# Moving the residual product behind the transposes of the gathered rows in a graph attention kernel

**Trace summary.** One profiled execution on the slowest core, in us unless ns is written; L12 is line 12 of the kernel. 1 busy time (PEld: TensorE's weight loads), 2 busy tenths in 40 slices (PEclk: granted clock), 3 DMA queues, 4 the chain that ended last, 5 costly groups with the idle time before them and its releaser, 6 DMA issues.

```text
span 1956.1 us, 104253 instructions
## 1 busy us (share of the span) xinstructions
PE 1870.5 (96%) x42794; PEld 1353.7 (69%) x42794; DVE 1582.5 (81%) x4288; ACT 1086.2 (56%) x2378; POOL 1299.7 (66%) x1269
## 2 busy tenths in 40 slices
PE   2899999999999999999999999999999999999996
PEld 1677777677767767776676777677677767777774
DVE  7888888788878878887887888788788878888873
ACT  1756555555655555565565566556556656555650
POOL 4776677577667667666666666666666666677661
PEclk9999999999999999999999999999999999999999
DMA  4466666566666666666666667666666766666652
GB/s 155 155 230 229 223 220 233 196 220 233 226 200 223 227 211 215 230 230 204 218 219 208 230 226 231 214 226 230 203 229 226 230 203 223 229 221 228 224 192 105
DMA packets 153598, 419.44 MB, mean 214 GB/s; under 512 B 23311, under 2 KB 32412, under 8 KB 153090
## 3 DMA queue, kind: packets, MB, share of 16 engines
q1 hardware_dynamic: 131826, 334.19, 48.7%
q0 software_dynamic: 21264, 78.31, 15.1%
HBM read 282.21 MB, written 156.12 MB: 224 GB/s over the span
## 4 chain that ended last, share of the span: by engine, by line
PE 72%; DVE 11%; DMA 9%; issue 5%; SPq 1%; ACT 1%; POOL 1%; DVEq 0%; POOLq 0%; ACTq 0%
PE op L1013 22%; PE tp L941 19%; PE op L1017 14%; PE gp L978 9%; DMA x_in<-in_x 8%; PE soft_bank L961 6%; DVE x_in L743 3%; DVE stats L633 2%; DVE stats L710 2%; PE soft_bank L987 1%; PE soft_bank L968 1%; DVE onehotT L750 1%; PE soft_bank L997 1%; SPq L364 1%; DVE own L718 1%
## 5 line engine op out<-in xcount | busy, mean ns | idle before, releaser
L1013 PE MATMUL op<-g_in,onehot 128*64 128x384 f32 (+1 forms) x2112 | 591.9, 496 | 21.4 <-DVE x_in L743 21.1
L484 POOL TENSOR_TENSOR g_in<-g_in,alpha 128x768 f32<-128x768 f32 x264 | 386.8, 1466 | 174.7 <-DVE alpha L787 174.7
L477 POOL TENSOR_SCALAR hn<-x_in,rstd,shift 128x768 f32<-128x768 f32 x396 | 385.0, 973 | 143.5 <-DVE shift L736 126.3
L743 DVE SCALAR_TENSOR_TENSOR x_in<-op,x_in 128x384 f32<-128x384 f32 x792 | 402.2, 549 | 84.6 <-PE op L1017 81.6
L1017 PEld LDWEIGHTS op<-wres_bd,hT 64*64 64x64 f32 x19008 | 314.3, 134 | 224.5 <-issue 224.5
L633 DVE BATCH_NORM_STATS2 stats<-x_in 128x6 f32<-128x384 f32 x792 | 401.8, 549 | 82.0 <-DMA x_in<-in_x 80.4
L555 ACT ACTIVATE hT<-tp 128x384 f32<-128x384 f32 x792 | 351.0, 502 | 209.8 <-PE tp L941 205.4
L562 ACT COPY heT<-tp 128x384 f32<-128x384 f32 x528 | 227.3, 482 | 272.8 <-PE tp L941 272.6
L468 POOL TENSOR_TENSOR rstd<-veps,neg_half 128x4 f32<-128x4 f32 x198 | 207.4, 1047 | 248.2 <-DVE veps L731 244.9
L1017 PE MATMUL op<-wres_bd,hT 64*64 64x64 f32 x19008 | 368.6, 222 | 0.0
L1013 PEld LDWEIGHTS op<-g_in,onehot 128*64 128x64 f32 (+1 forms) x2112 | 246.6, 164 | 168.3 <-issue 65.9
(11 more groups left out here) (115 smaller groups left out, 1063.8 us busy)
## 6 DMA issues: line engine op xcount, KB each, us to landing
x_in<-in_x SPq DMA_DIRECT2D x396, 384.0 KB, 4.5
out<-x_in SPq DMA_DIRECT2D x396, 384.0 KB, 3.8
locq<-loc_dram SPq DMA_DIRECT2D x66, 192.0 KB
segq<-seg_dram SPq DMA_DIRECT2D x66, 129.0 KB
g_in<-in_x,idx POOLq DMA_INDIRECT x264, 4.1
v<-v_dram SPq DMA_DIRECT2D x1, 384.0 KB
seg_dram<-seg SPq DMA_DIRECT2D x2, 129.0 KB
loc_dram<-win_near SPq DMA_DIRECT2D x2, 64.0 KB
```

Of the source, the lines that this page charges most:

```text
L477: nc.gpsimd.tensor_scalar(hn[:, t.ring(2), :], x_in[:, t.ring(X_RING), :], rstd[:, at, 0:1], shift[:, at, 0:1], ALU.mult, ALU.add).then_in ...
L484: nc.gpsimd.tensor_tensor(of_slot, of_slot, by_head, ALU.mult).then_inc(scaled, 1)
L743: v.scalar_tensor_tensor(rows_of[:, a], op[:, a, 0:HALF].rearrange("p (q d) -> p q d", d=D), 0.0, rows_of[:, a], ALU.max, ALU.add).then_in ...
L1013: mm(op[into:into + many, a, 0:HALF], onehot[:, r, at:at + many], of_side, start=True, stop=False)
```

**Starting point.**

- time, median of 3 runs: 1964.29 us (1962.11 to 1967.09)
- time of the profiled execution: 1958.02 us
- its span: 1956.1 us
- granted TensorE clock, mean: 0.996
- busy: TensorE, VectorE, GpSimd, ScalarE: 96%, 81%, 66%, 56%
- TensorE's share of the chain that ended last: 72%
- VectorE's, the DMA's: 11%, 9%
- TensorE idle ahead of the sums: 21.4 us, of it 21.1 until VectorE's finishing
- TensorE idle ahead of the residual's matmuls (L1017): 0.0 us
- weight loads idle ahead of the projection of slots (L978): 35.9 us over 264 windows

**Task.**

```python
def reference(x, src, dst, W, attn_l, attn_r, W_res):
    h = jnp.maximum(_layernorm(x, axis=-1), 0.0)
    hv = h.reshape(n, H, DIN)
    ft = jnp.einsum('nhd,od->nho', hv, W)
    a1 = jnp.sum(ft * attn_l, axis=-1)
    a2 = jnp.sum(ft * attn_r, axis=-1)
    e = jax.nn.leaky_relu(a1[src] + a2[dst], negative_slope=0.2)
    alpha = ...                       # softmax of e over the edges of one dst
    agg = jax.ops.segment_sum(alpha[:, :, None] * ft[src], dst, num_segments=n)
    res = jnp.einsum('nhd,od->nho', hv, W_res)
    return x + jax.nn.relu((agg + res).reshape(n, H * DOUT))
```

**Modification.**

`output` is split into `add_sums` and `add_residual`. The sums stay where they were, behind the transposes of rows. The residual of the same tile is issued later in the step: behind the turning of the attention terms, the transposes of slots and the summing of scores, and ahead of the slots' product with the weights. The instructions are the same.

```diff
-            def output(i, k):
+            def add_sums(i, k):
                 t, g = tile(i, k), group(i, k // TILES)
-                j = k % TILES
-                at_h = t.ring(HT_RING) * P
                 wait(pe, o_done, t.count(back=1) * 2)
-                parts = NODES_OF[j]
+                parts = NODES_OF[k % TILES]
                 pe.wait_ge(scaled, window(i, g.off * WINS + parts[-1][0]).count())
                 for a in range(2):
                     for n, at, into, many in parts:
                         r = window(i, g.off * WINS + n).ring(G_RING)
                         of_side = g_in[:, r, SIDE * a:SIDE * a + SIDE].rearrange("p (q d) -> p q d", d=WIDE)[:, :, 0:D]
                         mm(op[into:into + many, a, 0:HALF], onehot[:, r, at:at + many], of_side, start=True, stop=False)
+
+            def add_residual(i, k):
+                at_h = tile(i, k).ring(HT_RING) * P
                 for p in range(PAIRS):
                     for a, b in quarters:
                         d, n = slice(D * a, D * a + D), slice(D * b, D * b + D)
...
                     if tile(i, k).exists():
                         transposes(i, k)
                     if late.exists():
-                        output(i, k - OUT_LAG)
+                        add_sums(i, k - OUT_LAG)
                     if j == 0 and last.exists():
                         turn_a2(last)
                     if j == 2 and last.exists():
...
                         transposes_of_slots(i, k, j)
                     if j == 0 and last.exists():
                         sum_scores(last)
+                    if late.exists():
+                        add_residual(i, k - OUT_LAG)
                     if 1 <= j <= 4 and g.exists():
                         project_slots(i, k, j - 1)
                     if j == 5 and g.exists():
```

**Effect.** Slower: a run takes 2.5% more time than it did.

The kernel with the residual moved takes 2013.63 us (median of 4 runs, 2007.19 to 2018.72) against 1964.01 us for the kernel before. The ratio is 1.0249 (95% interval 1.0217 to 1.0282): slower by 2.5%, some 49 us.

The account below looks back on a forecast made before the run. TensorE, busy for 96% of the span, was taken as the bound. A 0.98 us delay less 0.2 us credit left 0.78 us in each of 66 groups: 51 us, or 2015 us; the forecast was 2013 us, between 1985 and 2032.

Parts of the forecast that it names:

- The wait at the sums of the second step: After a group's first step: finishing takes 1.13 us against about 0.65 from transposes' start to next sums, so TensorE waits 0.48 us.
- The later work of VectorE: Late first-step residual blocks in-order VectorE; statistics come 1.0 us later, third step's sums about 0.98 us later, 0.48 included.
- The 0.29 us that the old kernel already waited there: At the third step's sums: before the change TensorE already waits 0.29 us for VectorE's finishing of the second step.
- Later steps have room: After the first steps of a group the way is long enough, so no further loss was counted there.
- The credit of 0.2 us for closer packing on TensorE: Over four steps per group, a tenth of the 0.57 us weight-load idle time ahead of each residual comes back: 0.2 us.
- The same loss in each of 66 groups: Every group of six tiles loses 0.78 us, 51 us over all 66 groups.
- The way to the other side: Residual's weight-load idle is real TensorE time: four steps give back 1.7 us against 0.98, about 1915 us; faster: chance 0.08.

**Why the prediction was right, and where some of its steps failed.**

The prediction was 2013 us, slower, with a loss of 0.78 us in each of 66 groups; measured were 2013.63 us, and the mean of 55 steady groups grew from 28.69 to 29.47 us, by 0.78 us. The main cause is what it named: the moved residual of a group's first step ends later, so VectorE empties the two output banks later (its finishing), and TensorE's next sums wait for that at two places. TensorE's idle time until that finishing rose from 21.1 to 88.7 us. With the first step's residual alone moved, the kernel took 2015.3 us, the whole loss. With the new order kept and the waits brought back to 20.8 us by two other edits (VectorE's one-hot table made behind that finishing, and the sums of each bank waiting for that bank alone), it took 1936.93 us, 1.4% less than the kernel before.

Point by point, by the way from the sums of one step to those of the next:

- *The wait at the sums of the second step, put at 0.48 us: right in kind, a little large.* The way from the sums of the first step to those of the second grew by 0.39 us in the mean and 0.41 in the median. The wait stands in 52 of 55 groups, where it stood in 8.
- *The later work of VectorE, put at 0.50 us more at the sums of the third step: right in the median, large in the mean.* The finishing of the second step begins 5.31 us after that of the first, with VectorE at work but for 0.20 us. The way grew from 4.74 to 5.30 us in the median, 0.56 us; in the mean it grew by 0.32. With 1.28 us of VectorE's work moved behind that finishing, and TensorE's order that of the change, this wait fell from 38.1 to 0.3 us in 55 groups and the time from 2013.63 to 1971.05 us (ratios 1.0249 and 1.0069).
- *The 0.29 us that the old kernel already waited there: this step failed.* The timeline that it was read from is one of the 12 groups in 55 that had a wait there; the typical group had none. The change made it regular, in 53 of 55.
- *Later steps have room: this step failed, by little.* The ways from the fourth step's sums to the next group's grew by 0.03, 0.09 and 0.09 us in the mean, 0.21 together. Of this 0.17 us are TensorE's waits for finishing, which rose there from 1.4 to 10.8 us in 55 groups. Whether late rows made these finishings late stays open: VectorE's waits for rows were 83.1 us, against 80.4 before. With the residuals of the second to fourth steps alone moved, the kernel took 1969.66 us, 0.66% more than before, and VectorE waited 98.8 us for rows. With the loads of rows also issued ahead of the stores, that loss was gone (1962.74 us, ratio 1.0007); but this took away all waiting for rows, and the old order wasn't run with it.
- *The credit of 0.2 us for closer packing on TensorE, a tenth of the weight loads' idle time: about right, from an estimate that could have been far off.* The way from the third step's sums to the fourth's, with no wait in either kernel, shrank by 0.16 us. All waits for finishing in 55 groups rose from 12.2 to 68.2 us, 1.02 us in each; the groups grew by 0.78, so 0.24 us came back. With the waits at the old level the mean group took 28.39 us, 0.30 less than before.
- *The same loss in each of 66 groups: this step failed.* Every sixth group, in whose first step TensorE also waits 1.1 to 3.0 us for ScalarE, took 31.8 us before and after and lost nothing; the other 47 of the 55 lost 0.92 us each. Why the long groups were spared isn't shown.
- *The way to the other side, that all of the weight loads' idle time is TensorE's:* it fell. With the waits back at the old level the kernel is 1.4% faster than the one before, where 1.7 us of each group's 28.69 would have been 6%. Most of this idle time didn't go but moved to the block that now stands behind the sums. It fell by 98.0 us ahead of the residual (224.5 to 126.5) and by 31.8 us ahead of the slots' projection (35.9 to 4.1), and rose by 85.8 us ahead of the slots' transposes, the turning of the attention terms and that of the softmax weights. These are their weight loads, before and after:

```profile
L941 PEld LDWEIGHTS tp<-ident,g_in 128*128 128x128 f32 x1584 | 175.5, 141 | 13.3 <-issue 4.4
...
L968 PEld LDWEIGHTS soft_bank<-ident,a2T 128*96 128x96 f32 x132 | 11.4, 126 | 4.4
...
L997 PEld LDWEIGHTS soft_bank<-ident,wt 128*128 128x128 f32 x66 | 9.1, 138 | 5.4 <-DVE s L777 1.0
```

```profile
L941 PEld LDWEIGHTS tp<-ident,g_in 128*128 128x128 f32 x1584 | 185.1, 141 | 47.4 <-issue 29.6 <-ACT g_in L546 0.2
...
L968 PEld LDWEIGHTS soft_bank<-ident,a2T 128*96 128x96 f32 x132 | 16.4, 124 | 21.6 <-issue 12.8
...
L997 PEld LDWEIGHTS soft_bank<-ident,wt 128*128 128x128 f32 x66 | 9.1, 138 | 39.9 <-issue 38.9 <-DVE s L777 1.0
```

A part of the closer packing is to be seen in the starts: with transposes behind it the residual was followed after 0.86 us (from 1013.23 to 1014.09 before), with the slots' projection behind it after 0.75 us (from 1008.37 to 1009.12 after). Both the residual and the projection are of 64x64 blocks. The rows, of the kernel before and of the one after:

```profile
1013.23 0.93 PE L1017 MATMUL op<-wres_bd,hT 64*64 64x64 f32 x48
...
1014.09 0.88 PE L941 MATMUL tp<-ident,g_in 128*128 128x128 f32 x6
```

```profile
1008.37 0.93 PE L1018 MATMUL op<-wres_bd,hT 64*64 64x64 f32 x48
...
1009.12 0.88 PE L978 MATMUL gp<-w_v,heT 64*64 64x65 f32 x48
```

The Trainium skill, page "TensorEngine Tiling (Array Packing)", section "Key Properties", says that a change of the tiling mode drains TensorE, while another tile of the same mode doesn't need it. The trace agrees in direction, with 0.11 us less where two blocks of one form meet; no run here takes the drain apart from the rest of that difference.

VectorE doesn't go ahead of an instruction that waits. In 53 of the 55 groups after the change its finishing in the first step waited for the residual. In 41 of these the rows of the next statistics had landed at least 0.15 us before that finishing began, and the statistics still began 0.94 us behind its start, as it ended. The Trainium skill, page "TensorE: Matmul & The Clock Gate", section "Architectural detail: the array is 16× 32×32, not 1× 128×128", calls ScalarE's and VectorE's queues strict FIFO; these 41 groups agree.

So the closeness of 2013 to 2013.63 is partly luck. The first two waits were put at 0.98 us and came to 0.71 in the means of their ways; the later steps, left out, added 0.21, and the long groups pulled the mean down to the 0.78 that was forecast for all. The prediction's own sum gives 2015 us, and it gives no reason for the step from there to 2013.

**What to carry to other kernels.**

Before work on a busy engine is moved later, follow the buffer that it completes: time from the last write, through the engine that empties it, to the next write, against the work left between them. If the emptying engine works in order, add what stands behind its wait, up to its next delivery; here this second wait (38.1 us in 55 groups) was twice the first (19.3). Idle time that a profile shows ahead of one block can belong to its place: look whether it goes, or turns up ahead of the block that takes the place. Look for the wait in many groups of a timeline before a single one is called typical.

**What was not expected of the hardware.**

- Idle time of weight loads ahead of the residual, 0.57 us in each tile, belonged mostly to its place behind the sums: when 129.8 us of it went ahead of the residual and the projection, 85.8 us came up ahead of the blocks that took the place behind the sums, and TensorE's busy time fell by 20.6 us.
- With the residuals of the second to fourth steps alone moved and the loads of rows issued ahead of the stores, VectorE's waits for rows vanished in the 55 groups, but TensorE's idle time for nothing that the profile shows came to 9.9 us in the projection and 4.9 us in the residual, where the kernel before had 1.1 us and none. The cause is open.
